# Writing out the sixteen middle expert pairs in TensorE's program of a MoE, Mamba, MoE kernel

### What is the reference?

```python
def ffn(x, gate_w, gate_b, w1, b1, w2, b2):        # x: 4096 tokens x 128, after a layernorm
    top_l, top_i = top_k(x @ gate_w + gate_b, 3)   # 64 experts, 3 per token
    gates = softmax(top_l)
    buf = scatter(x, expert, position)             # 64 experts x 64 rows x 128, the rest is dropped
    h = gelu(einsum('ecd,edh->ech', buf, w1) + b1) # hidden size 512
    y = einsum('ech,ehd->ecd', h, w2) + b2
    return add_at_tokens(y * gates)

x = x + 0.5 * ffn(layernorm(x), ...)
x = x + mamba(layernorm(x), ...)                   # 16 sequences of 256
x = x + 0.5 * ffn(layernorm(x), ...)               # the same weights again
```

### Which lines change?

In TensorE's program alone the two passes of the loop become sixteen pairs written one after the other, in both feed-forward stages. The matmuls, their order and their waits stay as they are; the values to wait for become constants. ScalarE, VectorE and SyncE keep their loops.

```diff
-        def pipeline(e, ring, rounds, stages, start=0):
+        def pipeline(e, ring, rounds, stages, start=0, looped=True):
...
             one(start)
-            with e.Fori(start + 1, rounds - 1) as r:
-                one(r)
+            if looped:
+                with e.Fori(start + 1, rounds - 1) as r:
+                    one(r)
+            else:
+                for r in range(start + 1, rounds - 1):
+                    one(r)
             one(rounds - 1)
...
-            pipeline(e, RING, ROUNDS, [(3, t_in), (2, mm1), (1, ht), (0, mm2)])
+            pipeline(e, RING, ROUNDS, [(3, t_in), (2, mm1), (1, ht), (0, mm2)], looped=False)
```

### Where does the old version spend its time?

One profiled execution on the slowest core, in us unless ns is written; L12 is line 12 of the kernel. 1 busy time (PEld: TensorE's weight loads), 2 busy tenths in 40 slices (PEclk: granted clock), 3 DMA queues, 4 the chain that ended last, 5 costly groups with the idle time before them and its releaser, 6 DMA issues.

```text
span 785.4 us, 27833 instructions
## 1 busy us (share of the span) xinstructions
PE 661.6 (84%) x11802; PEld 394.6 (50%) x11802; DVE 591.7 (75%) x1006; ACT 446.5 (57%) x927; POOL 477.3 (61%) x308
## 2 busy tenths in 40 slices
PE   6538999999977989899999989898987169999857
PEld 2524655566654545454544545454546045555547
DVE  7993444443699999999999999999999944435425
ACT  2401554452789889889897989877614004444420
POOL 3004665540148998989899998999950035555520
PEclk8858999999999899999999999999998579999979
DMA  8997999727283250525225250522019978997438
GB/s 272 399 332 216 342 324 303 230 84 275 93 207 81 59 137 21 134 45 137 58 72 123 58 136 13 132 57 58 4 30 393 357 208 311 315 327 248 152 129 315
DMA packets 87061, 141.07 MB, mean 180 GB/s; under 512 B 9443, under 2 KB 34669, under 8 KB 85664
## 3 DMA queue, kind: packets, MB, share of 16 engines
q1 hardware_dynamic: 82528, 126.99, 52.6%
q0 software_dynamic: 4416, 12.39, 4.3%
HBM read 112.02 MB, written 27.57 MB: 178 GB/s over the span
## 4 chain that ended last, share of the span: by engine, by line
PE 58%; DVE 21%; ACT 6%; issue 5%; DMA 4%; another core or an unknown queue 3%; SPq 1%; POOL 0%; DVEq 0%; ACTq 0%; POOLq 0%
PE ps L925 13%; DVE BIG L1303 9%; PE ps L574 7%; PE ps L547 7%; PE ps L949 5%; PE ps L557 4%; PE ps L601 3%; DMA BIG<-y_dram 2%; PE ps L869 2%; PE ps L971 2%; PE ps L894 2%; PE ps L942 2%; ACT BIG L1173 2%; PE ps L537 2%
## 5 line engine op out<-in xcount | busy, mean ns | idle before, releaser
L1385 POOL TENSOR_TENSOR BIG<-BIG,R 128x1024 f32<-128x1024 f32 x127 | 299.7, 2388 | 26.1 <-DVE BIG L1303 25.9
L1303 DVE TENSOR_TENSOR_SCAN BIG<-BIG,ps 128x1024 f32<-128x1024 f32 x128 | 285.7, 2271 | 5.9 <-PE ps L925 4.8
L925 PE MATMUL ps<-BIG,stack 64*32 64x128 f32 x8192 | 151.7, 277 | 30.7 <-DVE BIG L1303 26.8
L925 PEld LDWEIGHTS ps<-BIG,stack 64*32 64x32 f32 x8192 | 116.1, 107 | 109.2 <-DVE BIG L1303 76.7
L771 POOL DMA_INDIRECT R<-xn_dram,tok_idx x64 | 65.1, 1018 | 90.7 <-DVE row_idx L704 70.9
L782 POOL DMA_INDIRECT y_dram<-BIG,row_idx x64 | 64.6, 1010 | 80.6 <-DVE BIG L728 34.9
L1173 ACT ACTIVATE BIG<-R,An 128x510 f32<-128x510 f32 x128 | 84.3, 710 | 5.9 <-DVE BIG L1303 5.8
L1173 ACT ACTIVATE BIG<-BIG,An 128x510 f32<-128x510 f32 x128 | 83.8, 709 | 0.2
L728 DVE COPY BIG<-ps 128x128 f32<-128x128 f32 x64 | 18.4, 288 | 86.1 <-remote 53.0
L413 ACT ACTIVATE BIG<-ps 128x128 f32<-128x128 f32 x64 | 16.9, 265 | 112.0 <-PE ps L537 75.1
L419 ACT ACTIVATE BIG<-BIG 128x512 f32<-128x512 f32 x64 | 40.2, 628 | 70.8 <-DVE BIG L720 62.0
(11 more groups left out here) (185 smaller groups left out, 957.2 us busy)
## 6 DMA issues: line engine op xcount, KB each, us to landing
BIG<-in_L_ffn_w SPq DMA_DIRECT2D x120, 512.0 KB
y_dram<-zeros SPq DMA_DIRECT2D x6, 2048.0 KB
BIG<-y_dram SPq DMA_DIRECT2D x18, 512.0 KB, 8.9
BIG<-dt_dram SPq DMA_DIRECT2D x32, 256.0 KB, 4.8
R<-c_dram SPq DMA_DIRECT2D x32, 256.0 KB, 4.6
R<-dt_dram SPq DMA_DIRECT2D x32, 256.0 KB, 4.8
xn_dram<-R POOLq DMA_DIRECT2D x2, 2048.0 KB, 11.0
dt_dram<-state_more SPq DMA_DIRECT2D x16, 256.0 KB, 2.1
```

Of the source, the lines that this page charges most:

```text
L925: last = nc.tensor.matmul(ps[CW * slot:CW * slot + CW, 2 * (st % 2) + b, :] .rearrange("p (g k s) -> p k g s", g=2, k=4)[:, k], dT[q % 2][ ...
L1303: nc.vector.tensor_tensor_scan(state[st % 3], dA[:, st % 6].rearrange("p b g t -> p (b g t)"), ps[:, u:u + 2, :].rearrange("p b n -> p (b ...
L1385: nc.gpsimd.tensor_tensor(prod[st % RP], state[st % 3].rearrange("p (b g t) -> p b g t", b=2, g=2), Cf[q % 2][:, 2 * gp:2 * gp + 2].rearra ...
```

### How fast was the old version?

| | before |
|---|---|
| median of 3 runs | 771.78 us |
| the profiled execution | 785.4 us span |
| PE busy | 661.6 us (84%), 11802 matmuls |
| DVE busy | 591.7 us (75%) |
| POOL busy | 477.3 us (61%) |
| ACT busy | 446.5 us (57%) |
| mean granted TensorE clock | 0.942 |
| DMA, bytes moved | 141.07 MB |
| instruction fetch, both queues | 1.69 MB |

### Did it help?

New time over old: 1.0046, so close to no change.

Written out, the kernel takes 776.75 us (median of 20 runs, 775.04 to 782.61) against 772.39 us before (20 runs, 768.61 to 778.10): ratio 1.0046, 95% interval 1.0029 to 1.0064. It is slower by about 4 us where 3 us faster were forecast, and outside the forecast range of 763.5 to 774.0.

The account below looks back on a forecast made before the run. TensorE was taken to bound the kernel where the change acts. Of a 7.9 us ceiling (3.1 plus 4.8), somewhat under half, 3 us, was taken as won: 771.8 less 3 is 768.8 us, range 763.5 to 774.0.

Parts of the forecast that it names:

- ceiling of 7.9 us: Both expert stages: the most the change could win, from loop losses of 3.1 and 4.8 us; 3 us was taken as won.
- What bounds the kernel in the expert stages: Expert stages: TensorE bounds, busy nearly throughout at the full granted clock, with 3.14 us per undisturbed pair.
- time saved there would come off the end: After each expert stage: what follows waits for it, so time taken out of the loop shortens the kernel.
- the first stage loses 3.1 us: First expert stage's loop: sixteen pairs take 53.35 us where sixteen times 3.14 is 50.24.
- the second 4.8 in the loop: Second expert stage's loop: 55.0 us from 675.26 to about 730.3, a loss of 4.8 us.
- TensorE's instruction stream arriving late: Expert loops: said to cause half-microsecond pauses every second pair, many inside `mm2`, such as 0.45 us before 118.93.
- The other side: Expert stages: later fetches double the loops' pauses, adding 7.9 us for 779.7 us; slower by over 1% had chance 0.07.

### Why was the prediction wrong?

The prediction said 768.8 us, 3 us faster, from a ceiling of 7.9 us that the loop was said to lose; measured were 776.75 us against 772.39, ratio 1.0046 (1.0029 to 1.0064). The loop lost nothing, and the written-out code moves all code behind it to another place in TensorE's fetch blocks, with which the kernel takes about 4 us more.

- **What bounds the kernel in the expert stages** was right. TensorE is busy for all of 97 to 124 and 124 to 151 us at a granted clock of 1.00, and a pair takes 3.14 us. That time saved there would come off the end was not tested, since none was saved.
- **The step that failed: "the first stage loses 3.1 us" and the second 4.8 in the loop.** Both were read, correctly, from one traced execution whose span of 785.4 us was 13.6 us above the median of 771.78 that was known. A second trace of the same kernel (771.1 us) has 50.29 us for the sixteen pairs in either stage, and the written-out kernel has 50.29 too. The register arithmetic and the branches cost nothing that shows, and the ceiling was zero. The difference of 1.8% between the page and the timed runs was larger than the whole ceiling of 1.0%, and should have taken the pauses' weight away.
- **"TensorE's instruction stream arriving late"** was not the cause of those pauses. In that trace no packet of TensorE's instructions comes between 120 and 155 us, in the loop's second pass, and the pauses go on about every second pair, one of 0.53 us before 133.33 among them. What caused them is open; none of the seven other traces has them.
- **The other side, that the new code is fetched too late in the expert stages under a busy DMA,** didn't happen either: the written-out pairs have no pause, at DMA shares of 1.03 and 0.88, although three instruction packets come between 120 and 155 us where the loop needs none.
- **What the prediction put at nothing, the place of the later code, is the main cause.** Writing out the pairs of the first stage adds 449 instructions to TensorE's program, and so moves all later code by 193 within its fetch blocks of 256 instructions. With the same pairs written out and the program padded to two blocks per stage, within 2 instructions, the kernel took 774.29 us, ratio 1.0010 (0.9988 to 1.0031). With the first stage alone written out it took 775.33 us, ratio 1.0041 (1.0015 to 1.0066), and padded 773.77 us, ratio 1.0003 (0.9986 to 1.0020). The loop left as it was and only moved by 191 instructions of satisfied waits took 778.40 us, ratio 1.0070, of which about 0.25% is, by an estimate from the traces, the waits themselves delaying the first dispatch.

That the place of the code causes the loss is shown by these runs, in both directions; each interval alone is wide, and those of the first stage with and without the padding just touch. How it costs the time is shown only in part. In the Mamba stage TensorE runs groups of 64 matmuls, over a hundred instructions in about 1.1 us, and stops inside some of them at a block border, with nothing to wait for: 1.38, 1.55 and 2.10 us between two matmuls in the kernel of the change, and a scan on VectorE waits up to 1.44 us behind them. But the kernels that lose nothing have such pauses too, at other matmuls: 4.0 to 5.7 us in all in the traces of the three moved kernels, 0 to 5.1 us in the five others, and 0 and 3.4 us in two traces of the same loop kernel. Open is also whether the second stage adds anything: written out alone, with the Mamba code in its place, it gave 1.0025 (1.0008 to 1.0041), against 1.0010 (0.9992 to 1.0029) for the unchanged kernel. It moves the code behind the second stage by 191, and no run has it padded by itself.

### What carries over to other kernels?

When the traced execution is slower than the timed runs by more than the effect you are after, get a second trace before pricing anything in it. Changing the number of instructions in TensorE's program moved everything behind it against the fetch blocks, here by 193 of 256, and the kernel took 0.46% more; a change of that size after such an edit may be the place of later code, and padding the program to a whole number of blocks told the two apart (1.0010). Put the padding where it hides in idle time, and look whether it did. When a trace shows pauses at block borders, look for them in the kernel that loses nothing as well before giving them the loss. The hardware loop of this kernel cost TensorE nothing (50.29 us with and without), and saved three packets from 120 to 155 us.

### What did the hardware show?

- TensorE's second pass over a loop of 478 recorded instructions fetched nothing: no packet on q8 between 120 and 155 us, where the pass runs from 124 to 149, and no pause at the branch, with 25.15 us from the first transpose of one pass to that of the next. Written out, the same stretch fetched three packets of 16 KB, with the same 25.15 us, and the sixteen pairs took the same 50.29 us.
- A packet of q8 is 16384 bytes and brings 256 instructions: 255.9 recorded for each in the kernel of the change (23542 over 92 steps) and with both stages padded (23802 over 93).
- TensorE can stop at a border of the blocks. From 180 to 570 us q8 brings 72 packets in the kernel of the change; at three of the borders TensorE stands for 1.38, 1.55 and 2.10 us inside a group of matmuls that has nothing to wait for, and inside the other groups of that line there is no pause of more than 0.5 us.
- Satisfied semaphore waits are not free. Two of them in a row are one instruction (130 waits, 65 instructions more on the page), and the instructions follow one another at 0.106 us. 130 of them, 65 instructions, fitted into 8.87 us of idle time that ended with VectorE (8.66 us in the loop kernel); 200 of them, 100 instructions, stretched the idle time to 10.83 us.
